# Writing out the edge loops of five engines in a graph-layer kernel, and gathering by the index table in place

**Trace summary.** One profiled execution on the slowest core, in us unless ns is written; L12 is line 12 of the kernel. 1 busy time (PEld: TensorE's weight loads), 2 busy tenths in 40 slices (PEclk: granted clock), 3 DMA queues, 4 the chain that ended last, 5 costly groups with the idle time before them and its releaser, 6 DMA issues. The chain is left out here.

```text
span 1685.9 us, 22697 instructions
## 1 busy us (share of the span) xinstructions
PE 1124.6 (67%) x6091; PEld 735.1 (44%) x6091; DVE 894.1 (53%) x1852; ACT 680.3 (40%) x870; POOL 1048.4 (62%) x977
## 2 busy tenths in 40 slices
PE   5727777877788788886556777778766678200773
PEld 4524444544444445454334454455444456100442
DVE  5847445554555555556545565666555666420442
ACT  2214445544454455543333443445333444000552
POOL 1338776777777777677776666766666670065554
PEclk9868888988899888988777787777877789555877
DMA  7574445444445444554434454444444442463441
GB/s 225 186 228 131 126 127 143 131 125 131 134 139 154 137 125 131 134 134 119 122 100 122 127 154 110 122 122 121 121 121 118 115 120 64 80 151 129 119 128 58
DMA packets 116931, 218.66 MB, mean 130 GB/s; under 512 B 21877, under 2 KB 80445, under 8 KB 116896
## 3 DMA queue, kind: packets, MB, share of 16 engines
q0 software_dynamic: 47328, 129.40, 27.5%
q1 hardware_dynamic: 69568, 88.84, 19.5%
HBM read 181.45 MB, written 38.67 MB: 131 GB/s over the span
## 5 line engine op out<-in xcount | busy, mean ns | idle before, releaser
L777 POOL DMA_INDIRECT msg<-y_dram,gather_index x831 | 910.5, 1096 | 427.8 <-issue 238.0
L803 PE MATMUL banks<-w_edge_split,attr_split 128*128 128x256 f32 x1680 | 337.0, 346 | 87.9 <-issue 39.5
L803 PEld LDWEIGHTS banks<-w_edge_split,attr_split 128*128 128x128 f32 x1680 | 261.8, 218 | 174.3 <-issue 143.3
L957 DVE TENSOR_TENSOR msg<-msg,banks 128x1024 f32<-128x1024 f32 x210 | 255.3, 1216 | 139.2 <-remote 95.9
L839 PE MATMUL banks<-node_rows 128*128 128x512 f32 x408 | 235.6, 707 | 81.6 <-issue 58.0
L1191 ACT ACTIVATE msg<-msg 128x1024 f32<-128x1024 f32 x210 | 221.2, 1053 | 120.7 <-DVE msg L957 84.9
L817 PE MATMUL banks<-msg,mask 128*32 128x256 f32 x1680 | 181.9, 426 | 80.0 <-issue 51.6
L1211 ACT COPY node_rows<-banks 128x512 f32<-128x512 f32 x102 | 59.8, 586 | 275.1 <-remote 170.2
L839 PEld LDWEIGHTS banks<-node_rows 128*128 128x128 f32 x408 | 81.2, 218 | 165.4 <-issue 135.0
L991 DVE TENSOR_REDUCE head_var<-node_rows 128x16 f32<-128x1024 f32 x51 | 62.2, 1220 | 164.6 <-ACT node_rows L1219 111.5
L977 DVE TENSOR_TENSOR attr_split<-attr_sb,attr_split 64x1536 fp32r<-64x1536 f32 x70 | 122.7, 1753 | 15.4 <-issue 11.1
(11 more groups left out here) (183 smaller groups left out, 1382.8 us busy)
## 6 DMA issues: line engine op xcount, KB each, us to landing
attr_sb<-in_attr SPq DMA_DIRECT2D x70, 384.0 KB
msg<-y_dram,gather_index POOLq DMA_INDIRECT x831
sorted_in<-empty_row SPq DMA_DIRECT2D x16, 650.0 KB
slot_rows<-sorted_in SPq DMA_DIRECT2D x16, 520.0 KB
node_rows<-in_x POOLq DMA_DIRECT2D x7, 896.0 KB, 7.0
mix_xt<-xt_dram SPq DMA_DIRECT2D x15, 384.0 KB
x_rows<-in_x SPq DMA_DIRECT2D x15, 384.0 KB
node_rows<-xt_dram SPq DMA_DIRECT2D x17, 256.0 KB
```

What stands on the lines that cost most here:

```text
L777: pool.indirect_dma_start(msg[:, c, g, :], None, y_dram, bass.IndirectOffsetOnAxis(ap=gather_index[:, h * TILES + t:h * TILES + t + 1], ax ...
L803: ins = pe.matmul(banks[:, (c % 2) * 2 + g // 2, (g % 2) * D:(g % 2 + 1) * D], attr_split[:, h, col:col + P], w_edge_split[:, part, :], st ...
L957: dve.tensor_tensor(m, m, banks[:, b:b + 2, :], ALU.add).then_inc(msg_added, 1)
```

**Old kernel.**

- median of 3 runs: 1687.36 us (1686.43 to 1689.35)
- profiled execution, its own time: 1690.44 us
- span of the profiled execution: 1685.9 us
- mean granted TensorE clock: 0.804
- gathers: first starts at 106.9 us, last ends at 1396.5 us

**Reference program.**

```
xn = layernorm(x)
msgs = silu(concat(xn[src], edge_attr) @ W + b)
gnn  = layernorm-like norm of segment_sum(msgs, dst) * gamma + beta
mix  = linear attention over all nodes: q (k^T v) / n, k and v normalised per head
x    = x + gnn + mix(xn) + bout
x    = x + expert FFN of layernorm(x): each node goes through the one expert of 32 that its router picks
```

**Modification.** All `Fori` loops of the five engines become plain Python loops, so that every step is written out as instructions with constant wait values and constant addresses. The gather reads its column of `src_i` in place; `gather_index`, the DVE copies, `index_made` and POOL's step of `pool_tick` go. POOL waits once for `src_i` to have landed, and then only for `segments_summed`. Nothing else of the order of work changes; the loops on PE and ACT keep all their instructions but those for registers and branches.

```diff
-            gather_index = sb_b("gather_index", [P, 2 * TILES], I32)
-            index_made = sem("index_made")
...
-                    with sp.Fori(1, KV_ITERS) as i:
+                    for i in range(1, KV_ITERS):
...
-                    with sp.Fori(KV_ITERS, C_FIRST + 1) as i:
+                    for i in range(KV_ITERS, C_FIRST + 1):
...
-                    with sp.Fori(C_FIRST + 1, NI - 1) as i:
+                    for i in range(C_FIRST + 1, NI - 1):
...
-                    def gather(i, h, first=False, last=False):
+                    def gather(s, k):
+                        c = s % 2 * QUADS + k
+                        if s >= 2:
+                            pool.wait_ge(segments_summed, (s - 2) * QUADS + k + 1)
+                        for g in range(LAST_GROUPS if s == NS - 1 else GROUPS):
+                            t = s * TILES + k * GROUPS + g
+                            pool.indirect_dma_start(
+                                msg[:, c, g, :], None, y_dram, bass.IndirectOffsetOnAxis(ap=src_i[:, t:t + 1], axis=0),
+                                bounds_check=N_NODES - 1, oob_is_err=False).then_inc(gathered[c], 16)
+
+                    pool.wait_ge(src_landed, 16)
+                    for s in range(NS):
                         for k in range(QUADS):
-                            c = h * QUADS + k
-                            pool.wait_ge(index_made, i * NQ + c + 1)
-                            if not first:
-                                pool.wait_ge(segments_summed, i * NQ + c + 1 - NQ)
-                            pool.sem_inc(pool_tick, 1)
-                            for g in range(LAST_GROUPS if last else GROUPS):
-                                t = k * GROUPS + g
-                                pool.indirect_dma_start(
-                                    msg[:, c, g, :], None, y_dram,
-                                    bass.IndirectOffsetOnAxis(ap=gather_index[:, h * TILES + t:h * TILES + t + 1], axis=0),
-                                    bounds_check=N_NODES - 1, oob_is_err=False).then_inc(gathered[c], 16)
-                    for h in range(2):
-                        gather(0, h, first=True)
-                    with pool.Fori(1, NI - 1) as i:
-                        for h in range(2):
-                            gather(i, h)
-                    gather(NI - 1, 0)
-                    gather(NI - 1, 1, last=True)
+                            gather(s, k)
...
-                    with pe.Fori(2, KV_ITERS) as i:
+                    for i in range(2, KV_ITERS):
...
-                    with pe.Fori(C_FIRST + 3, NI - 1) as i:
+                    for i in range(C_FIRST + 3, NI - 1):
...
-                    def copy_index(i, c):
-                        dve.tensor_copy(gather_index[:, c * GROUPS:(c + 1) * GROUPS],
-                                        src_i[:, bass.ds(i * 2 * TILES + c * GROUPS, GROUPS)]).then_inc(index_made, 1)
...
                         dve.tensor_tensor(m, m, banks[:, b:b + 2, :], ALU.add).then_inc(msg_added, 1)
-                        if not last:
-                            copy_index(i + 1, c)
...
-                    dve.wait_ge(src_landed, 16)
-                    for c in range(NQ):
-                        copy_index(0, c)
...
(the loops of DVE and ACT as those of PE)
```

More of the change, by code:

```diff
@@ L1154, in _ @@
                     supertiles(1, kv_part=True, kv_before=True, c_first=-1)
-                    with dve.Fori(2, KV_ITERS) as i:
+                    for i in range(2, KV_ITERS):
                         supertiles(i, kv_part=True, kv_before=True)
@@ L1167, in _ @@
                     supertiles(C_FIRST + 2, n=1, c_first=2)
-                    with dve.Fori(C_FIRST + 3, NI - 1) as i:
+                    for i in range(C_FIRST + 3, NI - 1):
                         supertiles(i, n=i - (C_FIRST + 1))
@@ L1261, in _ @@
                     supertiles(1, kv_part=True, kv_before=True, c_first=-1)
-                    with act.Fori(2, KV_ITERS) as i:
+                    for i in range(2, KV_ITERS):
                         supertiles(i, kv_part=True, kv_before=True)
@@ L1270, in _ @@
                     supertiles(C_FIRST + 2, n=1, c_first=2)
-                    with act.Fori(C_FIRST + 3, NI - 1) as i:
+                    for i in range(C_FIRST + 3, NI - 1):
                         supertiles(i, n=i - (C_FIRST + 1))
```

**Forecast.** POOL, 91% occupied, was taken to bound the kernel. From 1690.4 us, less 6 (resume), 0.3 (start) and 0 (code), came 1684, or 1681 on the median's scale; 1 us more for fewer stops gave 1680, range 1646 to 1699.

**Outcome.** The kernel now needs 1.6% less time.

The changed kernel takes 1660.99 us (median of 4 runs, 1658.88 to 1663.26) where the one before takes 1687.39 in the same comparison: ratio 0.9842, 95% interval 0.9824 to 0.9861. It is 1.6% or 26 us faster. Forecast was a gain of 0.4%, 1680 us, in a range of 1646 to 1699. The sign is right and the time lies in the range, but the gain is three and a half times the forecast's 7 us.

What follows compares the result with a forecast made beforehand.

Steps and rivals of the forecast that it cites:

- What bounds the kernel: Edge stage: POOL, 91% occupied, sets the pace and pays for stops when PE's word comes late while gathers are in flight.
- The start: POOL's first gather waits for the table instead of DVE's first copy: 0.3 us earlier, at least 0, at most 1.18.
- POOL's resume: POOL before each quad: without the tick, 0.1 us less at each of 59 stops, 6 us; least 0, most 45.
- The rival that the wait would lose its whole 0.76 us: POOL's resume behind ACT at stops: 45 us saved, 1642 us; shares the larger gain's chance of 0.20.
- The index copies: DVE in the edge stage: 210 copies, 37.6 us, and 162 address computations leave; costed at nothing under POOL's pace.
- The rival that the chain gets their 37.6 us: Edge stage bound by the chain PE, DVE, ACT, PE: 1644 us, partial gain 1645 to 1671; shares larger gain's chance 0.20.
- More code: Instruction fetches of all engines: at most 88 packets more, 123 in all; taken as 0, at most 150 us.
- no change: POOL's stops: set by when PE's word gets through, 0.1 us sooner is given back at the next; 1687 us, chance 0.22.
- slower through fetches: POOL's written-out code: 11 packets fetched as it runs, 18 us lost if POOL stands for each; 1699 us, chance 0.20.
- the rival that each loop end costs a fetch: POOL's 33 branches each cost a hidden fetch of 1.7 us: 56 us would go, 1625 us; chance 0.03.
- the rule of the Trainium skill: Loop branches: a taken branch outside the two pages held forces a fetch before execution goes on; kernels prefer full unrolling.
- the loop ends: Branches: POOL's 33 take 1.5 us, nothing won; PE's and DVE's lie under POOL's pace, PE's uncovered worth 6 us.

Runs made afterwards that it cites:

- The cut kernels: The changed kernel and the kernel before, each without three of four gathers from step 1 on: 1269.56 us and 1304.32 us.

**Why the prediction was wrong in size.**

**What bounds the kernel** was right, and is shown: without most gathers a step takes 24.7 us instead of 36, with four buffers the lateness of 197 us of gathers changes nothing. That PE's word is late while gathers run at full rate, and not at a quarter of it, is shown too (115 us of waits against 0.5). What delays it isn't: the records show the effect, not the place.

**The start** can't be told: the first gather came at 106.68, 0.24 us earlier (0.3 forecast), but in the traces of the variants with whole gathers it starts anywhere from 103.3 to 106.9.

**POOL's resume** was right in its size per stop, 0.08 us measured where 0.1 was forecast, and gives 4 us. The rival that the wait would lose its whole 0.76 us is refuted: 0.78 us are left.

**The index copies** were rightly costed at nothing as work: one or four of them at constant addresses change nothing. The rival that the chain gets their 37.6 us is refuted in its mechanism, though its partial-gain range, 1645 to 1671, holds the result. So that the time lies in the forecast's range is owed to that rival's bound, not to the mechanism forecast.

**More code** was right to be costed at nothing: 95 packets, below the bound of 123, and no more stops that end in "issue". The rivals of no change and of slower through fetches fell. So did the rival that each loop end costs a fetch (1625, by 56 us on POOL): POOL's loop and waits together are worth 10 to 13 us, and PE's and ACT's loops, put back, at most 0.3%. But the prediction goes too far where it says that the trace disagrees with the rule of the Trainium skill that it quotes. The instruction queues moved 0.74 MB more for 25 more copies of a step on three engines and 33 on POOL. That is an estimate of 30 KB per step for all engines together, and a packet of q8 is 0.26 MB / 16 = 16 KB. So the branches of these loops may never have been the case that the rule speaks of.

**The step that failed** is that the work of the loops was put at nothing: "On PE and DVE the loop ends lie under POOL's pace too", the 162 address computations under "I cost this at nothing", and for POOL "nothing is won there". I counted the branches and these computations, and left out the other register operations: in the edge stage of the kernel before DVE ran 659 of the kind FUSED_REGOPS, 49.6 us in all, 162 of them for the copies (the changed kernel runs 140, 17.3 us). I held them covered because DVE was idle 46% of the time. Put back, DVE's loops with the copies in them cost 0.7 to 0.9% (11 to 15 us) and POOL's loop and waits 0.6 to 0.8% (10 to 13 us, of which 4 are the forecast resume). Together they make about the 1.6%. In the two first traces the 22 us came out as twelve stops fewer, the very case that the prediction named as making it wrong. The other traces don't bear out that count as the mechanism: 55 stops with four copies at the changed kernel's time, 44 with DVE's loops, whose median is longer.

**What stays open.** Four copies behind each add cost nothing, and DVE's loops do, though their register work is less (23 us of FUSED_REGOPS and 15 us of ALU_OP beyond the changed kernel's, against 822 copies of 0.18 us). That register operations stand ahead of an instruction that others wait for, and the copies behind it, would explain the difference; it was only argued, not tried. The cut kernels can't decide it, since the granted clock differs there between the two. Nor is POOL's part shared out between its loop and its wait for copies.

**What to carry to other kernels.**

An engine's idle time doesn't tell which work is free on it: here the same idle time covered four copies behind each add and not the loops. So put one piece back at a time before calling it covered. Where one engine paces a stage with a few stops per step, read the number of stops as well as their length, in more than one trace. Looped stretches can be compared with written-out ones in the same trace, as steps 17 to 21 allowed here (35.7 us against 37.0 and 38.4 before); but they differ in other work too (35.9 against 36.2 and 36.9 after). To learn what sets a pace, cut the suspected work to a quarter and look at who stops waiting, and compare the granted clock before reading a difference between two such cuts.

**What the runs showed of the hardware that was not expected.**

The time around the span of the profile depends on PE's loops. An execution takes 3.7 to 4.6 us more than its span in each kernel with loops on PE (the one before, and the runs with only POOL written out, with PE's loops put back and with the former kernel cut), and 1.5 to 2.0 us in each without, DVE's, ACT's, SP's and POOL's loops among them. So PE's loops cost some 2.5 us outside of the span (0.15%), a tenth of the whole gain, which no view of the profile shows.

Four message buffers instead of six, and with them gathers that are late 76 times, left the time of the kernel unchanged (0.9840).

PE's word to DVE and POOL comes late while POOL gathers at full rate: the updates of `segments_summed` follow the recorded end of their matmuls by more than 2 us in 83 of 199 cases, and in 1 of 198 with a quarter of the gathers.
